# A fused Flamingo layer: attention heads written out in full, weight chunks in the first seven batches, norm rows stored ahead of the next context's load, outputs in five transfers

## The chip, the cores and the metric

The kernel runs on one core of a Trainium2 chip. Its engines work side by side, each through its own list of instructions in order: TensorE (PE; PEld is its weight load), VectorE (DVE), ScalarE (ACT), GpSimd (POOL), and SyncE (SP), which here only issues DMA transfers. Engines wait for each other on semaphores. The metric is the device time of one execution in microseconds (us); the median of three is told.

## The reference

```python
x = x + tanh(g_xattn) * xattn(layernorm(x), ctx)        # x: (8, 256, 256), ctx: (8, 1601, 128)
x = x + tanh(g_ffn) * ffn(layernorm(x))
# xattn, 16 heads of 128: q = rmsnorm(xn @ Wq) * gq;  k = rmsnorm(ctx @ Wk) * gk;  v = ctx @ Wv
#   softmax(q k^T / sqrt(128)) v, heads joined, @ Wo
# ffn: logits = x @ router_w.T; each token goes to its best of 8 experts, scaled by sigmoid(top logit):
#   routed = (up * silu(gate)) @ down_proj[e];  shared = (silu(x @ sg) * (x @ su)) @ sd;  sum of both
```

Everything is float32. The kernel splits each operand in a float16 high and low part and multiplies three times (`splits3`, L349 to L351).

## The kernel before

**Attention.** There are 8 batches of 16 heads, 128 heads in a row. One `period` per head and engine issues that engine's work of several heads at once, since each head is spread over six periods: query, query by keys, scores (into three PSUM banks), DVE's product of scores and key norms with a running maximum (`scaled`, L1448, tile sp), the exponent on ACT (L1191), its float16 high half on ACT (L1198, tile pq_hi), the low half on POOL (L677, for the first 128 queries) or DVE (L1469, for the others), four DMA transposes issued by SP (`turn_hi` L505, `turn_lo` L511, into pt_hi and pt_lo), the product with the context, and the projection. The pq tiles have one buffer for each half of the queries: ACT may write the next head's pq_hi only after the transposes of the last one have landed. SP also loads, for each head, one row of inverse key norms spread to all partitions (`load_rk`, L496, tile rk_bcast).

**The ring.** While a batch runs, the keys' norms of the next one are made: transposes of its context (C0 to C3), 52 key products K (four per tile of 128 rows) whose squares ACT makes (k_sq, L1141) and DVE sums (L1365), a Newton root on POOL (`key_norms`), transposes of the result (R0 to R3, copied by ACT into rkt, L1150), and `store_rk`, which writes the rows to DRAM. The table `RING` sets in which slot of which head each stands. Heads 13 to 15 of a batch and the whole last batch have no K work. For the first batch `EARLY_KEYS` and `SECOND_KEYS` spread this over periods -3 to 2; the rows of the first four heads are stored by `first_rk` in period -2.

**The loop.** `periods` runs periods -3 to 2 as straight code, then a loop of three turns of 32 periods (two batches; 3 to 98), then 99 to 130 as straight code. In the loop the numbers that semaphores are waited for, and some addresses, come from registers.

**Weights.** The feed-forward weights are split by POOL in chunks of 512 columns: load by DMA, cast (L666), subtract (L668), store by DMA (L670), load of the next (L658). `chunk_of` puts six chunks into heads 3 to 8 of each batch, and in the last batch six more, of the shared expert, into heads 9 to 14.

**Start.** In period -3 SP comes to the load of the second batch's context (`load_ctx`), which waits until POOL has split the first one (`ctx_low`, L724; ACT's part is L1158) in period -1; `first_rk` stands behind it on SP.

**Feed-forward.** Ten tiles of tokens through the shared expert (`shared`), during which the router's choice is made (DVE: `choose`, `token_scores`, `expert_tiles`, `token_slots`, `tile_owners`; PE: `logits`, `ranks`) and POOL scatters the tokens by expert (L773); 23 sorted tiles through the experts (`routed`); then the last six shared tiles, while POOL gathers the routed results (L779). DVE adds the gathered results to the tokens (`add_routed`, L1622) and the shared ones (`add_shared`, L1638); SP writes the 16 tiles out, one transfer each, in a loop (L599).

Of the kernel before, what the change touches and what calls it, by code (L numbers as in the profile page):

```python
# [31 lines left out]
ds = bass.ds  # L32

P = 128
# [46 lines left out]
def flamingo_layer(nc, x, ctx, g_xattn, g_ffn, Wq, Wk, Wv, Wo, gq, gk,  # L81
# [18 lines left out]
    LOGITS_AFTER, RANKS_AFTER = 1, 3  # L100
# [19 lines left out]
    SECOND_KEYS = ["", "", "K0 K1", "K2 K3", ""]  # L120
# [25 lines left out]
    for n in range(3):  # L146
        for slot in range(5):
            for step in (SECOND_KEYS if n == 1 else RING[n])[slot].split():
                kind, i = step[0], int(step[1:])
                EARLY_SLOTS[n][slot].append((1, "C", i) if kind == "C" else (1, "K", n - 1, i))  # L150
# [11 lines left out]
    with top:  # L162
# [284 lines left out]
        def periods(pairs, period):  # L447

            for n in range(-3, 3):
                period(n // H, n % H)  # L450
            with pairs as j:
                for n in range(3, 2 * H + 3):
                    period(Batch(j, n // H), n % H)
            for n in range(H * (B - 2) + 3, B * H + 3):
                period(n // H, n % H)

        @block.sync
        def _(sp):
# [81 lines left out]
            def period(b, h):  # L540
# [10 lines left out]
                if h == LOAD_AT and prepares(b + 2):  # L551
                    sp.wait_ge(ctx_lo_s, 3 * (b + 2))
                    sp.sem_inc(paced_sp, 1)
                    sp.wait_ge(k_ps, ctx_use(b + 1, 3).done)
                    sp.sem_inc(paced_sp, 1)
                    load_ctx(b + 2)
# [13 lines left out]
            periods(sp.Fori(0, B // 2 - 1), period)  # L570
# [26 lines left out]
            with sp.Fori(0, NT) as t:  # L597
                sp.wait_ge(f_done, t + 1)
                sp.dma_start(out.rearrange("b (t p) m -> p (b t) m", p=P)[:, ds(t, 1), :], x_all[:, ds(t, 1), :]  # L599
                             ).then_inc(st, 16)  # L600
            sp.wait_ge(st, 16 * NT)
# [3 lines left out]
        def _(pool):  # L605
# [37 lines left out]
            assert KT * F2 % CHUNK == 0 and CHUNK % DM == 0 and CHUNKS % 2 == 0 and 2 * CHUNKS <= H and E == B  # L643
# [83 lines left out]
            def chunk_of(b, h):  # L727

                if prepares(b) and 3 <= h < 3 + CHUNKS:
                    one = b if type(b) is int else b * 1  # L730
                    w = gate_up[ds(one, 1)]
                    return (one, h - 3, b * CHUNKS + h - 3), (w[:, :, 0:FF], w[:, :, FF:F2], down[ds(one, 1)])
                if is_batch(b, B - 1) and 3 + CHUNKS <= h < 3 + 2 * CHUNKS:
                    return (E, h - 3 - CHUNKS, b * CHUNKS + h - 3), (sh_gate, sh_up, sh_down)
                return None

            def period(b, h):
# [29 lines left out]
            periods(pool.Fori(0, B // 2 - 1), period)  # L767
# [16 lines left out]
        def _(pe):  # L784
# [195 lines left out]
            periods(pe.Fori(0, B // 2 - 1), period)  # L980
# [127 lines left out]
        def _(act):  # L1108
# [97 lines left out]
            def period(b, h):  # L1206
# [20 lines left out]
                if is_batch(b, -1) and h == H - 1:  # L1227
# [6 lines left out]
            periods(act.Fori(0, B // 2 - 1), period)  # L1234
# [74 lines left out]
        def _(dve):  # L1309
# [227 lines left out]
            periods(dve.Fori(0, B // 2 - 1), period)  # L1537
# [64 lines left out]
            def routing(t):  # L1602
# [4 lines left out]
                elif t == 2:  # L1607
                    token_scores()
                elif t == RANKS_AFTER:
# [5 lines left out]
            def add_routed(t):  # L1615
# [4 lines left out]
                else:  # L1620
# [25 lines left out]
            def tile(kind, i, t, u, more, more2):  # L1646
# [5 lines left out]
                if kind == "shared":  # L1652
                    add_shared(i, t)

            def experts(kind, count, first, i0, p0):
# [6 lines left out]
                if kind == "shared":  # L1662
                    for t in range(count):
# [3 lines left out]
                        elif t >= count - 2:  # L1667
                            for n in range(4 * (t + 2 - count), 4 * (t + 3 - count)):
# [11 lines left out]
            for t in range(8, NT):  # L1680
                add_routed(t)
# [27 lines left out]
```

## Time and profile before

| | |
|---|---|
| median of 3 runs | 2036.5 us (2035.79 to 2042.57) |
| the profiled execution: time, span | 2035.38 us, 2033.8 us |
| busy: PE, DVE, ACT, POOL | 92%, 73%, 67%, 49% |
| mean granted TensorE clock | 0.98 of full speed |
| start (before the first transposes) | 0 to 108 us |
| heads 0 to 111 (batches 0 to 6) | 108 to 1590 us |
| the last batch, to the first shared tile | 1590 to 1820 us |
| feed-forward | 1820 to 2034 us |

The span runs from the first to the last instruction; the time of an execution has a little around it. All transfers run on 16 DMA engines; a share above 1 in the windows' table means that transfers overlap on them. A line's waiting time says how long its engine stood idle just before that instruction and what released it. In the times of one POOL line (L677, once a head) the pace of the heads can be read: head n starts it at the time shown.

### The profile page before, as it was taken

To read this page: it belongs to the slowest core of one execution; us is meant where nothing else is said; L and a number is where in the kernel's file an instruction comes from. 1 tells how busy PE (TensorE), PEld (TensorE's weight loads), DVE (VectorE), ACT (ScalarE), POOL (GpSimd) and SP (SyncE) were. 2 spreads that over 40 slices of the span, in tenths; PEclk is the share of its full clock that TensorE was granted. 3 is DMA by queue.
4 is the path that set the end of the run, shared out by engine and by line. 5 is a ranking of instruction groups with operands and counts; after the bars stand their busy time and mean duration, and the time that the engine had idled before them with its cause. 6 is when DMAs were issued, how large, how long until landed. Compare 5 with 4: busy or idle time off the path is not lost.

```text
span 2033.8 us, 45792 instructions
## 1 busy us (share of the span) xinstructions
PE 1873.6 (92%) x13346; PEld 1302.6 (64%) x13346; DVE 1484.6 (73%) x3274; ACT 1353.2 (67%) x1970; POOL 1005.8 (49%) x1544
## 2 busy tenths in 40 slices
PE   6689999999999999999999999999999988778996
PEld 3356667666766666667676676677666755555663
DVE  4578877888778878887788788877887766764333
ACT  4577777777777777777777777777777755433331
POOL 3256554565456544655466446554656555513002
PEclk8899999999999999999999999999999989899998
DMA  5379999999999999999999999999999999975112
GB/s 182 108 160 233 207 188 217 224 217 196 222 209 223 180 226 217 227 178 236 192 237 196 202 222 224 197 213 212 230 217 170 234 221 221 215 189 230 53 49 89
DMA packets 929599, 399.73 MB, mean 197 GB/s; under 512 B 874928, under 2 KB 902720, under 8 KB 928192
## 3 DMA queue, kind: packets, MB, share of 16 engines
q1 hardware_dynamic: 919168, 364.18, 86.5%
q0 software_dynamic: 10176, 32.51, 5.5%
q8 instruction: 116, 1.90, 0.4%
q14 instruction: 139, 1.14, 0.2%
HBM read 153.30 MB, written 25.20 MB: 88 GB/s over the span
## 4 chain that ended last, share of the span: by engine, by line
PE 75%; issue 7%; SPq 6%; DVE 6%; DMA 2%; ACT 2%; POOL 2%; DVEq 0%; POOLq 0%; ACTq 0%
PE bank L349 16%; PE bank L350 15%; PE bank L351 15%; PE score_banks L349 8%; PE score_banks L351 8%; PE score_banks L350 8%; SPq L511 3%; SPq L505 2%; DVE sp L1448 2%; PE bank L903 1%; DMA rk_bcast<-keys_inverse_norms 1%; POOL pq_lo L677 1%; DVE ht_lo L1632 1%; DVE ssc L1365 1%; PE bank L1034 1%
## 5 line engine op out<-in xcount | busy, mean ns | idle before, releaser
L1448 DVE CUSTOM_DVE_ANT_0 sp<-score_banks,rk_bcast 128x802 f32<-128x802 f32 (+1 forms) x512 | 507.2, 991 | 267.2 <-PE score_banks L351 227.9
L677 POOL TENSOR_TENSOR pq_lo<-sp,pq_hi 128x1601 f16<-128x1601 f32 x128 | 414.8, 3241 | 535.4 <-ACT pq_hi L1198 535.4
L349 PE MATMUL bank<-pt_hi,ctx_hi 128*128 128x256 f16 (+1 forms) x1664 | 456.6, 274 | 25.3 <-issue 25.3
L351 PE MATMUL bank<-pt_hi,ctx_lo 128*128 128x256 f16 (+1 forms) x1664 | 456.2, 274 | 0.0
L350 PE MATMUL bank<-pt_lo,ctx_hi 128*128 128x256 f16 (+1 forms) x1664 | 456.1, 274 | 0.0
L1198 ACT ACTIVATE pq_hi<-sp 128x1601 f16<-128x1601 f32 x256 | 393.4, 1537 | 90.2 <-DMA pt_lo<-pq_lo 89.3
L1191 ACT ACTIVATE sp<-sp,nbias,rq 128x1601 f32<-128x1601 f32 x256 | 439.6, 1717 | 7.4 <-DVE nbias L1458 5.2
L1141 ACT ACTIVATE k_sq<-bank 128x512 f32<-128x512 f32 (+1 forms) x416 | 248.0, 597 | 293.6 <-PE bank L351 263.9
L349 PE MATMUL score_banks<-ctxt_hi,qp_hi 128*128 128x401 f16 (+1 forms) x1024 | 344.6, 337 | 52.4 <-DVE mx L1448 45.8
L350 PE MATMUL score_banks<-ctxt_lo,qp_hi 128*128 128x401 f16 (+1 forms) x1024 | 343.2, 335 | 0.0
L351 PE MATMUL score_banks<-ctxt_hi,qp_lo 128*128 128x401 f16 (+1 forms) x1024 | 343.1, 335 | 0.0
L1365 DVE TENSOR_REDUCE ssc<-k_sq 128x4 f32<-128x512 f32 (+1 forms) x416 | 279.8, 680 | 23.2 <-ACT k_sq L1141 22.2
L1469 DVE TENSOR_TENSOR pq_lo<-sp,pq_hi 128x1601 f16<-128x1601 f32 x128 | 240.2, 1876 | 35.3 <-ACT pq_hi L1198 35.1
L349 PEld LDWEIGHTS bank<-pt_hi,ctx_hi 128*128 128x128 f16 (+1 forms) x1664 | 166.9, 100 | 103.0 <-issue 32.3
L350 PEld LDWEIGHTS bank<-pt_lo,ctx_hi 128*128 128x128 f16 (+1 forms) x1664 | 163.7, 98 | 71.4 <-issue 0.9
L349 PE MATMUL bank<-wk_hi,ctxt_hi 128*128 128x512 f16 (+1 forms) x416 | 160.7, 386 | 27.3 <-DVE ctxt_lo L1371 23.2
L351 PEld LDWEIGHTS bank<-pt_hi,ctx_lo 128*128 128x128 f16 (+1 forms) x1664 | 163.4, 98 | 20.5
L349 PEld LDWEIGHTS score_banks<-ctxt_hi,qp_hi 128*128 128x128 f16 x1024 | 100.1, 98 | 98.1 <-DVE mx L1448 65.4
L350 PE MATMUL bank<-wk_lo,ctxt_hi 128*128 128x512 f16 (+1 forms) x416 | 160.3, 385 | 0.0
L351 PE MATMUL bank<-wk_hi,ctxt_lo 128*128 128x512 f16 (+1 forms) x416 | 160.0, 385 | 0.0
L351 PEld LDWEIGHTS score_banks<-ctxt_hi,qp_lo 128*128 128x128 f16 x1024 | 100.4, 98 | 75.8 <-issue 2.2
L350 PEld LDWEIGHTS score_banks<-ctxt_lo,qp_hi 128*128 128x128 f16 x1024 | 100.9, 99 | 27.1 <-issue 0.2
(277 smaller groups left out, 3155.1 us busy)
## 6 DMA issues: line engine op xcount, KB each, us to landing
rk_bcast<-keys_inverse_norms SPq DMA_DIRECT2D x128, 800.5 KB, 5.6
split_weights<-w POOLq DMA_DIRECT2D x54, 256.0 KB, 5.3
w<-split_weights SPq DMA_DIRECT2D x8, 1536.0 KB, 17.0
w_f<-_L_ffn_gate_up_proj_dram POOLq DMA_DIRECT2D x32, 256.0 KB, 5.9
ctx_f<-in_ctx_dram SPq DMA_DIRECT2D x8, 768.0 KB
pt_hi<-pq_hi SPq DMA_TRANSPOSE x256, 5.7
pt_lo<-pq_lo SPq DMA_TRANSPOSE x256, 5.1
w_f<-in_L_ffn_down_proj_dram POOLq DMA_DIRECT2D x16, 256.0 KB, 6.7
```

Source lines behind the costliest of these rows:

```text
L349: pe.matmul(ps, lhs[0], rhs[0], start=start, stop=False)
L350: pe.matmul(ps, lhs[0], rhs[1], start=False, stop=False)
L351: return pe.matmul(ps, lhs[1], rhs[0], start=False, stop=stop)
L505: sp.dma_start_transpose(pt_hi[:, u, q, :, :], pq_hi[q][:, :]).then_inc(pt_ld[u][q], 16)
L511: sp.dma_start_transpose(pt_lo[:, u, q, :, :], pq_lo[q][:, :]).then_inc(pt_ld[u][q], 16)
L677: pool.tensor_tensor(pq_lo[0][:, 0:KV], SP[u][0][:, :], pq_hi[0][:, 0:KV], ALU.subtract).then_inc(s_lo0, 1)
L1141: act.activation(k_sq[0:r, square_of(u), :], ps[0:r, :], ACT.Square).then_inc(k_free[u.bank], 1)
L1191: act.activation(SP[u][q][:, :], SP[u][q][:, :], ACT.Exp, bias=nbias[:, q:q + 1], scale=rq[:, q, h:h + 1], accum_out=psum_p[:, u, q:q + 1] ...
L1198: act.activation(pq_hi[q][:, 0:KV], SP[u][q][:, :], ACT.Copy).then_inc(s_hi, 1)
L1365: dve.tensor_reduce(ssk[0:r, t, i * 4:(i + 1) * 4], k_sq[0:r, square_of(u), :].rearrange("p (h d) -> p h d", h=4), X, ALU.add).then_inc(kn ...
L1448: dve.tensor_tensor_reduce(two(SP[u][q]), ps, two(RK[u]), 1.0, NEG, ALU.mult, ALU.max, mx2[:, q, j % 2:j % 2 + 1]).then_inc(s_scd, 1)
L1469: dve.tensor_tensor(pq_lo[1][:, 0:KV], SP[u][1][:, :], pq_hi[1][:, 0:KV], ALU.subtract).then_inc(s_lo1, 1)
```

## The change

`periods` issues all 134 periods as straight code. The chunks are numbered through, eight to a batch (heads 3 to 10) for six batches, six in the seventh, and none in the last. In the start ACT's and POOL's split of the first context moves from period -1 to -3 (on POOL ahead of the split of Wq's second half, which moves from -2 to -3), the load of the second context moves on SP behind `first_rk`, and the first transposes of that context move from period 0 to 1. In the feed-forward `ranks`, `expert_tiles` and `token_slots` come one shared tile earlier (and `tile_owners` with them); twelve of the sixteen `add_routed` move behind the third, fourth and fifth of the last shared tiles, the last four ahead of the last `add_shared`; the outputs go out in five transfers (4, 4, 4, 3 and 1 tiles).

```diff
-    LOGITS_AFTER, RANKS_AFTER = 1, 3
+    LOGITS_AFTER, RANKS_AFTER = 1, 2
...
-    SECOND_KEYS = ["", "", "K0 K1", "K2 K3", ""]
+    SECOND_KEYS = ["C0", "", "K0 K1", "K2 K3", ""]
...
-            for step in (SECOND_KEYS if n == 1 else RING[n])[slot].split():
+            for step in ([""] * 5, SECOND_KEYS, RING[2])[n][slot].split():
...
-            for n in range(-3, 3):
-                period(n // H, n % H)
-            with pairs as j:
-                for n in range(3, 2 * H + 3):
-                    period(Batch(j, n // H), n % H)
-            for n in range(H * (B - 2) + 3, B * H + 3):
+            for n in range(-3, B * H + 3):
                 period(n // H, n % H)
...
-                if h == LOAD_AT and prepares(b + 2):
+                if (h == LOAD_AT if n is None or n >= 0 else n == -1) and prepares(b + 2):
...
-            with sp.Fori(0, NT) as t:
-                sp.wait_ge(f_done, t + 1)
-                sp.dma_start(out...[:, ds(t, 1), :], x_all[:, ds(t, 1), :]).then_inc(st, 16)
+            parts = [slice(0, 4), slice(4, 8), slice(8, 12), slice(12, NT - 1), slice(NT - 1, NT)]
+            for part in parts:
+                if part.stop < NT:
+                    sp.wait_ge(f_done, part.stop)
+                else:
+                    sp.wait_ge(f_acc, NT + NS + 1)
+                sp.dma_start(out...[:, part, :], x_all[:, part, :]).then_inc(st, 16)
...
+            PER_BATCH = -(-(E + 1) * CHUNKS // (B - 1))
...
             def chunk_of(b, h):
+                n = b * PER_BATCH + h - 3
+                if not (prepares(b) and 3 <= h < 3 + PER_BATCH and n < (E + 1) * CHUNKS):
+                    return None
+                e, c = n // CHUNKS, n % CHUNKS
...
-                if is_batch(b, -1) and h == H - 2:
-                    split_wq(1)
-                if is_batch(b, -1) and h == H - 1:
+                if is_batch(b, -1) and h == H - 3:
                     for i, k in enumerate(SPLIT_AT):
                         ctx_low(0, i, k)
+                    split_wq(1)
...
-                if is_batch(b, -1) and h == H - 1:
+                if is_batch(b, -1) and h == H - 3:
                     for k in SPLIT_AT:
                         ctx_high(0, k)
...
-                elif t == 2:
+                elif t == RANKS_AFTER:
                     token_scores()
-                elif t == RANKS_AFTER:
                     expert_tiles()
                     token_slots()
...
                 if kind == "shared":
+                    if t == NT - 1:
+                        for n in range(NT - 4, NT):
+                            add_routed(n)
+                        dve.wait_ge(f_done, NT)
                     add_shared(i, t)
...
-                        elif t >= count - 2:
-                            for n in range(4 * (t + 2 - count), 4 * (t + 3 - count)):
+                        elif 2 <= t < count - 1:
+                            for n in range(4 * (t - 2), 4 * (t - 1)):
                                 add_routed(n)
...
-            for t in range(8, NT):
-                add_routed(t)
```

In the start, SP's list before has the second context's load (ctx_f) ahead of the store of the first norm rows (rkt to keys_inverse_norms) and of their spreading (rk_bcast).

```order
L460 DMA ctx_f<-in_ctx_dram 128x12x128 [waits ctx_lo_done,ring_ps]
L462 DMA ctx_f<-in_ctx_dram 65x128
L530 DMA keys_inverse_norms<-rkt 4x1601 [waits ring_free1,ring_free0]
L496 DMA rk_bcast<-keys_inverse_norms 128x1601 [waits wsplit,rk_stored]
L536 DMA sorted_tokens<-pt_hi 128x23x256 [waits consts_done]
L505 DMA_TRANSPOSE pt_hi<-pq_hi 128x13x128 [waits wsplit,pv_done,p_hi_done]
```

The same place of the changed kernel:

```order
L525 DMA keys_inverse_norms<-rkt 4x1601 [waits ring_free1,ring_free0]
L491 DMA rk_bcast<-keys_inverse_norms 128x1601 [waits wsplit,rk_stored]
L531 DMA sorted_tokens<-pt_hi 128x23x256 [waits consts_done]
L455 DMA ctx_f<-in_ctx_dram 128x12x128 [waits wsplit,ctx_lo_done,ring_ps]
L457 DMA ctx_f<-in_ctx_dram 65x128
L500 DMA_TRANSPOSE pt_hi<-pq_hi 128x13x128 [waits pv_done,p_hi_done]
```

The store no longer has the wait for the split context (ctx_lo_done) in front of it; the load, with that wait, now stands between the clearing of sorted_tokens and the first transpose.

On POOL, in the last batch before, each head's low half (pq_lo) is followed by one chunk: cast, subtract, store and load of the next.

```order
L677 TENSOR_TENSOR pq_lo<-sp,pq_hi 128x1601
L717 TENSOR_TENSOR rden<-rden,g 128x2
L666 CAST w<-w_f 128x512
L668 TENSOR_TENSOR w<-w_f,w 128x512
L670 DMA split_weights<-w 256x1x512
L658 DMA w_f<-in_L_ffn_shared_up_w_dram 128x512
L677 TENSOR_TENSOR pq_lo<-sp,pq_hi 128x1601
```

The same place of the changed kernel, where rs is the root of the query norms:

```order
L676 TENSOR_TENSOR pq_lo<-sp,pq_hi 128x1601
L716 TENSOR_TENSOR rden<-rden,g 128x2
L676 TENSOR_TENSOR pq_lo<-sp,pq_hi 128x1601
L716 TENSOR_TENSOR rden<-rden,g 128x2
L366 TENSOR_SCALAR rs<-rs 128x4
```

The twelve casts, subtractions, stores and loads of the last batch are gone from there.

At the end of the program DVE before adds the last shared tile (from the bank) and after it twelve routed tiles (from ys_in).

```order
L1638 SCALAR_TENSOR_TENSOR x_all<-bank,gates,x_all 128x256
L1622 SCALAR_TENSOR_TENSOR x_all<-ys_in,gates,x_all 128x256 x4
L1632 TENSOR_TENSOR ht_lo<-bank,ht_hi 128x512
L1638 SCALAR_TENSOR_TENSOR x_all<-bank,gates,x_all 128x256
L1622 SCALAR_TENSOR_TENSOR x_all<-ys_in,gates,x_all 128x256 x12
```

The same place of the changed kernel:

```order
L1635 SCALAR_TENSOR_TENSOR x_all<-bank,gates,x_all 128x256
L1619 SCALAR_TENSOR_TENSOR x_all<-ys_in,gates,x_all 128x256 x4
L1629 TENSOR_TENSOR ht_lo<-bank,ht_hi 128x512
L1619 SCALAR_TENSOR_TENSOR x_all<-ys_in,gates,x_all 128x256 x4
L1635 SCALAR_TENSOR_TENSOR x_all<-bank,gates,x_all 128x256
```

The last addition is now that of the last shared tile, and no routed one stands behind it.

## Rows read from the trace of the kernel before

**Rows 1.** Windows: us, busy time (and instructions) of each engine, clock, DMA share, GB/s.

```profile
core 0: us, PE busy (x) PEld busy (x) DVE busy (x) ACT busy (x) POOL busy (x), PEclk, DMA share, GB/s
1623.00:1791.00 168.00, 135.11 (x946) 95.03 (x947) 118.94 (x280) 92.00 (x113) 93.06 (x126) 0.91 1.16 218
746.00:956.00 210.00, 204.26 (x1502) 145.69 (x1501) 169.73 (x377) 157.31 (x225) 118.31 (x182) 1.00 1.03 214
```

**Rows 2.** SP's longest wait in batch 3 (746 to 956 us): total, times, longest.

```profile
SPq L502 <- PE bank L351: 26.2, 12, 5.4
```

**Rows 3.** SP's longest wait in the last batch (1599 to 1790 us).

```profile
SPq L504 <- ACT pq_hi L1198: 1.6, 4, 0.6
```

**Rows 4.** POOL's timeline, L677 of heads 32, 48, 64, 96, 109, 112, 115, 127.

```profile
532.17 3.24 POOL L677 TENSOR_TENSOR pq_lo<-sp,pq_hi 128x1601 f16<-128x1601 f32 x1 [8.01 <-ACT pq_hi L1198]
...
746.26 3.24 POOL L677 TENSOR_TENSOR pq_lo<-sp,pq_hi 128x1601 f16<-128x1601 f32 x1 [8.29 <-ACT pq_hi L1198]
...
956.23 3.24 POOL L677 TENSOR_TENSOR pq_lo<-sp,pq_hi 128x1601 f16<-128x1601 f32 x1 [8.10 <-ACT pq_hi L1198]
...
1380.47 3.24 POOL L677 TENSOR_TENSOR pq_lo<-sp,pq_hi 128x1601 f16<-128x1601 f32 x1 [8.12 <-ACT pq_hi L1198]
...
1557.08 3.24 POOL L677 TENSOR_TENSOR pq_lo<-sp,pq_hi 128x1601 f16<-128x1601 f32 x1
...
1590.48 3.23 POOL L677 TENSOR_TENSOR pq_lo<-sp,pq_hi 128x1601 f16<-128x1601 f32 x1 [8.35 <-ACT pq_hi L1198]
...
1623.37 3.23 POOL L677 TENSOR_TENSOR pq_lo<-sp,pq_hi 128x1601 f16<-128x1601 f32 x1 [1.27 <-ACT pq_hi L1198]
...
1791.14 3.21 POOL L677 TENSOR_TENSOR pq_lo<-sp,pq_hi 128x1601 f16<-128x1601 f32 x1 [6.98 <-ACT pq_hi L1198]
```

**Rows 5.** POOL's timeline, L677 of batch 3's heads 3 to 6, 9 and 10.

```profile
785.12 3.23 POOL L677 TENSOR_TENSOR pq_lo<-sp,pq_hi 128x1601 f16<-128x1601 f32 x1 [2.54 <-ACT pq_hi L1198]
...
798.48 3.23 POOL L677 TENSOR_TENSOR pq_lo<-sp,pq_hi 128x1601 f16<-128x1601 f32 x1 [6.23 <-ACT pq_hi L1198]
...
812.75 3.24 POOL L677 TENSOR_TENSOR pq_lo<-sp,pq_hi 128x1601 f16<-128x1601 f32 x1 [1.15 <-ACT pq_hi L1198]
...
825.68 3.23 POOL L677 TENSOR_TENSOR pq_lo<-sp,pq_hi 128x1601 f16<-128x1601 f32 x1 [4.21 <-ACT pq_hi L1198]
...
866.04 3.23 POOL L677 TENSOR_TENSOR pq_lo<-sp,pq_hi 128x1601 f16<-128x1601 f32 x1 [1.59 <-ACT pq_hi L1198]
...
878.96 3.23 POOL L677 TENSOR_TENSOR pq_lo<-sp,pq_hi 128x1601 f16<-128x1601 f32 x1 [2.48 <-ACT pq_hi L1198]
```

**Rows 6.** The start: timelines of DVE, ACT and SP.

```profile
76.60 0.69 DVE L1365 TENSOR_REDUCE ssc<-k_sq 128x4 f32<-128x512 f32 x1 [0.25 <-ACT k_sq L1141]
91.68 0.99 DVE L1448 CUSTOM_DVE_ANT_0 sp<-score_banks,rk_bcast 128x802 f32<-128x802 f32 x1 [14.39 <-DMA rk_bcast<-keys_inverse_norms]
...
54.85 0.69 ACT L1150 ACTIVATE rkt<-bank 4x512 f32<-4x512 f32 x2 [0.26 <-PE bank L850]
...
76.47 1.76 ACT L1158 ACTIVATE ctx_hi<-ctx_f 128x768 f16<-128x768 f32 x3
...
82.50 0.27 SPq L530 DMA_DIRECT2D keys_inverse_norms<-rkt  x1
```

**Rows 7.** PE's timeline at the loop's first return (head 35).

```profile
562.12 0.34 PE L349 MATMUL score_banks<-ctxt_hi,qp_hi 128*128 128x400 f16 x1 [2.24 <-issue]
```

**Rows 8.** PE's timeline where the routed tiles begin.

```profile
1875.84 0.41 PE L1050 MATMUL bank<-ident,xs_in 128*128 128x128 f32 x2 [1.49 <-issue]
```

**Rows 9.** The end: timelines of SP and DVE.

```profile
2016.93 15.14 SPq L599 DMA_DIRECT2D out_dram<-x_all  x16
...
2020.93 0.48 DVE L1638 SCALAR_TENSOR_TENSOR x_all<-bank,gates,x_all 128x256 f32<-128x256 f32 x1 [2.44 <-PE bank L351]
2021.34 4.83 DVE L1622 SCALAR_TENSOR_TENSOR x_all<-ys_in,gates,x_all 128x256 f32<-128x256 f32 x12
```

**Rows 10.** The page's DMA queues that fetch instructions: packets, MB, share.

```profile
q8 instruction: 116, 1.90, 0.4%
q14 instruction: 139, 1.14, 0.2%
```

More of the change, by code:

```diff
@@ L445, in score_pair, with periods @@
             return s_banks[:, j % 2:j % 2 + 2, 0:cn], slice(c0, c0 + 2 * cn), cn
-        def periods(pairs, period):
-            for n in range(-3, 3):
-                period(n // H, n % H)
-            with pairs as j:
-                for n in range(3, 2 * H + 3):
-                    period(Batch(j, n // H), n % H)
-            for n in range(H * (B - 2) + 3, B * H + 3):
+        def periods(period):
+            for n in range(-3, B * H + 3):
                 period(n // H, n % H)
@@ L569, in load_router @@
                 sp.dma_start(rw, router_w).then_inc(f_small, 16)
-            periods(sp.Fori(0, B // 2 - 1), period)
+            periods(period)
             w16_rows = w16_dram.rearrange("(e p) c -> p e c", p=P)
@@ L596, in _ @@
                 tile_io(j, j % 4, more=j + 4 < NS)
-            with sp.Fori(0, NT) as t:
-                sp.wait_ge(f_done, t + 1)
-                sp.dma_start(out.rearrange("b (t p) m -> p (b t) m", p=P)[:, ds(t, 1), :], x_all[:, ds(t, 1), :]
-                             ).then_inc(st, 16)
-            sp.wait_ge(st, 16 * NT)
+            parts = [slice(0, 4), slice(4, 8), slice(8, 12), slice(12, NT - 1), slice(NT - 1, NT)]
[4 more added lines that the diff above has]
+                    sp.wait_ge(f_acc, NT + NS + 1)
+                sp.dma_start(out.rearrange("b (t p) m -> p (b t) m", p=P)[:, part, :], x_all[:, part, :]).then_inc(st, 16)
+            sp.wait_ge(st, 16 * len(parts))
         @block.gpsimd
@@ L641, in split_wq @@
                     pool.tensor_tensor(wq_lo[:, k, cols], stage_wq[s][k], wq_hi[:, k, cols], ALU.subtract).then_inc(w_split, 1)
-            assert KT * F2 % CHUNK == 0 and CHUNK % DM == 0 and CHUNKS % 2 == 0 and 2 * CHUNKS <= H and E == B
+            assert KT * F2 % CHUNK == 0 and CHUNK % DM == 0 and CHUNKS % 2 == 0
+            PER_BATCH = -(-(E + 1) * CHUNKS // (B - 1))
             def load_weights(gate, up, down_w, c, n):
@@ L727, in chunk_of @@
             def chunk_of(b, h):
[L729 to L735, printed above, removed]
+                n = b * PER_BATCH + h - 3
+                if not (prepares(b) and 3 <= h < 3 + PER_BATCH and n < (E + 1) * CHUNKS):
+                    return None
+                e, c = n // CHUNKS, n % CHUNKS
+                if e == E:
+                    return (E, c, n), (sh_gate, sh_up, sh_down)
+                return (e, c, n), (gate_up[ds(e, 1)][:, :, 0:FF], gate_up[ds(e, 1)][:, :, FF:F2], down[ds(e, 1)])
             def period(b, h):
@@ L766, in _ @@
             key_norms(0, 0)
-            periods(pool.Fori(0, B // 2 - 1), period)
+            periods(period)
             pool.wait_ge(f_zero, 16)
@@ L978, in period @@
                     value_out_weights(*((0, 4) if h == H - 3 else (4, 8)))
-            periods(pe.Fori(0, B // 2 - 1), period)
+            periods(period)
             def logits():
@@ L1232, in period @@
                         token_hi(g, bank[g % 2])
-            periods(act.Fori(0, B // 2 - 1), period)
+            periods(period)
             def silu_of(i, u):
@@ L1535, in period @@
                         token_lo(g, bank[g % 2])
-            periods(dve.Fori(0, B // 2 - 1), period)
+            periods(period)
             chain = Chain(dve, f_chain)
@@ L1619, in add_routed @@
                     dve.wait_ge(f_acc, t + 2)
-                else:
+                elif t < NT - 1:
                     dve.wait_ge(f_acc, t + NS + 2)
```

## The prediction, made before the changed kernel ran

> **What bounds the kernel now.** I read the page first (TensorE busy 92% of the span), then the windows by stage, then each stage's waits and timelines, because a change in a stage is worth what ends last there. In batch 3, which stands for the first seven, PE works 204.26 of 210 us at full clock: PE is the bound, and DVE (169.73), ACT (157.31) and POOL (118.31) have room [rows 1]. The DMA share there is 1.03, so the transfers too are dense, but SP, which issues the transposes, stands idle for PE for 26.2 us of the batch: it is ahead of PE by about 1.6 us a head [rows 2]. The last batch is another matter. From head 115 to 127 PE works only 135.11 of 168 us, its granted clock is down to 0.91 (a mean over 2.4 GHz with some stretches at 1.2), the DMA share is 1.16, and SP's longest sum of waits is 1.6 us: it issues back to back [rows 1, 3]. So the transfers bound that batch, and what stands on POOL beside the heads there is a chunk each. Outside the heads there are the start, where DVE stands 14.39 us for the norm rows [rows 6], and the end, where SP still issues outputs after DVE's last addition [rows 9].
>
> The profiled execution took 2035.38 us, with a span of 2033.8; the median of the runs shown is 2036.5, so 1.1 above it. The sum is made against 2035.38.
>
> **The last batch loses its twelve chunks: -33.** Head 115 starts POOL's L677 at 1623.37 and head 127 at 1791.14: 167.77 us for twelve heads, 13.98 each, one chunk in each. Heads 109 to 115 have neither chunk nor K work: 1557.08 to 1623.37 is 66.29 for six, 11.05 each [rows 4]. At that pace twelve heads take 132.6, a gain of 35.2. I take 2 off, because DVE, busy 118.94 us in these heads (9.9 each), is then close to the pace and has work there that heads 109 to 115 lack (the tokens' layer norm). Bounds: no K-less head should be slower than batch 3's head 9, which has K work and no chunk, 12.92 (866.04 to 878.96) [rows 5], so at least 12 x (13.98 - 12.92) = 12.7; and PE's busy time at full clock is 135.11 x 0.91 = 123, so at most 45.
>
> **The twelve chunks that move into heads 9 and 10 of batches 0 to 5: +2.** Head 5 of batch 3 has a chunk and took 812.75 to 825.68 = 12.93; head 9 has none, and took 12.92; both hold one split of the next context and K work. Head 3, with a chunk, took 13.36 [rows 5]. So a chunk costs 0 to 0.44 us in a head that PE bounds, 0 to 6 for twelve. It is covered by SP's 26.2 us [rows 2] for the transfers, and by DVE, ACT and POOL's free time for the work. The cover is thinnest on POOL at head 10, where L677 comes 2.48 us after POOL ran dry [rows 5]: a cast and a subtraction there may run over it, but only late pq_lo costs, and its transposes are the second pair on SP. I take 2.
>
> **Heads in full: -6.5.** At the loop's returns PE stands still: at the first, 2.24 us idle that no engine released [rows 7], and there are two returns, so 4.5. Another reading is the length of a batch: batch 2, with a return in it, took 746.26 - 532.17 = 214.09; batch 3 took 209.97, and batch 6, already straight code, 1590.48 - 1380.47 = 210.01 [rows 4]. So 4.1 for a batch with a return, 8.2 for the two, and 9 is my upper end. I take 6.5 between 4.5 and 9. Straight code brings no gain inside a turn, by batches 3 and 6. By the Trainium skill ("Advanced Engine Details and Errata", Sequencer and Instruction Queues) an unconditional branch takes about 51 ns and a compare with a branch about 108: by that page two returns would be an estimated 0.3 us. The measured 2.24 a return speaks against counting the branch alone.
>
> **Norm rows ahead of the context's load: -12.** The first four heads' rows are copied into rkt by ACT at 54.85 + 0.69 = 55.5, but SP stores them only at 82.50, since the load ahead of them on its list waits for the first context's split, of which ACT's part runs at 76.47. DVE's first product starts at 91.68, 9.18 after the store [rows 6]. Now ACT's three copies (1.76 in all) stand ahead of rkt: about 57.3, store at once, rows there at 66.5. DVE then isn't held by them but by its own list, which is free at 76.60 + 0.69 = 77.29, shifted by the 1.76 to 79.05. The gain is 91.68 - 79.05 = 12.6. Up to 3 us of it may be PE work that ran under the stall and now runs after it; up to 2 more may come because PE does not stand idle. Bounds 9 to 15; I take 12. What else moves: POOL's split of Wq's second half and the context comes earlier, into time before the products in which POOL too waited for them. SP's queue is reordered: the store, the spreading and the clearing of sorted_tokens now pass the context's load, which the first transposes then queue behind. That load goes out once ACT and POOL have split the first context, in the same early period, so at about 66 us, well ahead of the first transposes at 95 or later; if POOL were so late with ctx_low that the load waited beyond that, the transposes and with them the heads would wait for it one for one.
>
> **Routing one tile earlier: -0.6.** PE stands 1.49 us where the routed tiles begin, for the sorted tokens [rows 8]. With the ranks a shared tile (about 4 us, by my reading of ten in that stage) earlier the scatter and the loads come earlier, and the wait goes; DVE's longer list in one tile may take 0.9 of that back. Bounds 0 to -1.5.
>
> **The end: -9.8.** SP's sixteen issues take 15.14 us, 0.95 each, and end at 2016.93 + 15.14 = 2032.07; the span ends at 2033.8, 1.7 later. DVE's last shared addition ends at 2020.93 + 0.48 = 2021.41, the twelve routed ones after it take 4.83 [rows 9]. Now four of the routed tiles each go behind three earlier tiles, four transfers lie under the last tiles' products, and only one issue of one tile follows 2021.41: 2021.4 + 0.95 + 1.7 = 2024.0, 9.8 less. If a transfer issues in a third of the time it is 2023.5; if the gathers were late for a group of four, the DVE additions (0.4 each) would delay the last tile by at most 12 x 0.4 = 4.8. Bounds -5 to -10.3.
>
> Sum: -33 + 2 - 6.5 - 12 - 0.6 - 9.8 = -59.9, so 2035.4 - 59.9 = 1975.5 for a like execution, and 1976.5 (rounded from 1976.6) with the 1.1 of the median. The ends seldom fall together, and the weak end of the first term, -12.7, is far from its nearest row, so the likeliest's own range is 1964 to 1990.
>
> **Rivals.** *The chunks only move.* If the twelve chunks cost in their new heads what they seem to cost in the last batch, 13.98 - 11.05 = 2.9 each, or if the last batch is slow for its own transposes and not for the chunks, the first term is gone: -59.9 + 33 = -27, 2009. For it: DMA share 1.03 in batch 3 leaves little room [rows 1]. Against: head 5 with a chunk is as long as head 9 without [rows 5], and heads 109 to 115 run at 11.05 without chunks [rows 4]. The Trainium skill ("DMA: Bandwidth & Descriptors", Issuing engines are not separate DMA queues) says that transfers from all issuing engines end on the same 16 engines and interleave; that speaks for this rival, and the trace agrees with the sharing (shares above 1) but not, by heads 5 and 9, with the price. Chance 0.10.
>
> *The start gives nothing.* The product no longer waits for its rows, but the K work and the query norms of the first heads are then late, or the context's load holds the transposes: -12 becomes 0, 1988. For it: the second context's first transposes and K work already are spread over the same periods. Against: DVE is the engine that waited, and its own list ends at 77.29 [rows 6]. Chance 0.10.
>
> *Straight code runs short of instructions (slower).* In place of 32 heads walked three times, the list holds 96. If an engine must then wait for its next instructions once a head, as PE does at a return, 2.24 [rows 7], that is 96 x 2.24 = 215, 2190. It decides from (2036.5 - 1976.5) / 96 = 0.63 us a head. For it: the heads in full make PE's list a good deal longer. Against: batch 6 is straight code and as fast as batch 3, 210.0 both [rows 4]; and the queues that fetch instructions already moved 3.04 MB in 255 packets at shares of 0.4% and 0.2% [rows 10], so the loop's turns are fetched again too. Chance 0.04.
>
> **How the numbers follow.** Forecast 0.76, the rivals 0.10, 0.10 and 0.04. A measurement of this kernel tells a difference from no change at about 0.3%, 6 us. The first three cases are faster by far more, which leaves 0.95 for faster, 0.01 for no change (several terms failing together) and 0.04 for slower. The second rival lies in the likeliest's own range; of the forecast's 0.76 some 0.06 lies outside it. Widening to 1962 below and 1994 above takes in smaller terms in the start and the end, and leaves out the first rival and the third, 0.14, and about 0.05 of the rest.
>
> **What would show it.** Last batch: L677 of heads 115 to 127 at about 11 us each, clock back near 1.00, SP with waits again; if it stays near 14, the first term is wrong and the transposes bound that batch by themselves. Batches 0 to 5: 210 each, heads 9 and 10 as before; if these are 2 or 3 us longer, the first rival. Heads 35 and 67: no 2.24 idle; idle time put down to "issue" spread over many heads would be the third. Start: the store right after rkt at about 57, DVE's first product at about 79; if it still waits, what for tells the second rival. Routed tiles: no wait ahead of the first one. End: the last addition a shared one, one output issue behind it, the span's end 2.6 us later. The forecast is wrong if a batch among the first seven grows by more than 5 us, or if the last gains less than 20.

## The result, and the profile after

The changed kernel took 1985.56 us (median of four runs, 1976.85 to 1986.67) beside 2037.62 of the kernel before: 0.9731 of its time, interval 0.9699 to 0.9764. Timed twice more beside other kernels on other occasions, it was 0.9696 (0.9667 to 0.9725) and 0.9691 (0.9650 to 0.9733). By the medians beside it that is 52, 63 and 63 us faster; 59.9 had been summed. The profiled execution took 1986.67, with a span of 1984.6.

By stage, against [rows 4] and the starts of the stages before: head 0 comes 18.0 us earlier (89.9 for 107.9), heads 0 to 111 take 1484.4 in place of 1482.6, heads 112 to 114 0.5 less, heads 115 to 127 142.5 in place of 167.8, head 127 to the first routed tile 87.7 in place of 84.7, and from there to the end 147.7 in place of 158.0. The 84.7 belongs to that one execution: the other twelve profiles of this study, those with nothing changed in that stretch among them, have 85.3 to 89.0.

The last batch first. The windows of the changed kernel (columns as in [rows 1]): batch 3, then heads 115 to 122, then heads 123 to 126.

```profile
core 0: us, PE busy (x) PEld busy (x) DVE busy (x) ACT busy (x) POOL busy (x), PEclk, DMA share, GB/s
726.40:936.40 210.00, 202.26 (x1467) 142.97 (x1466) 166.79 (x370) 154.44 (x221) 123.90 (x190) 0.99 1.05 216
1606.70:1693.70 87.00, 84.60 (x658) 62.84 (x658) 71.95 (x171) 62.81 (x80) 42.10 (x60) 1.00 1.15 233
1693.70:1749.20 55.50, 44.17 (x291) 30.68 (x291) 42.65 (x110) 29.47 (x32) 15.90 (x20) 0.88 0.87 178
```

Eight heads run at 10.9 each with PE at work all but 2.4 of 87 us: that is better than the 11.05 assumed. The DMA share is still 1.15, at 233 GB/s for 218, so the share alone doesn't tell a stretch that the transfers hold up from one that they don't. By rate and time a head moves 2.5 MB in place of 3.1, and PE's waits for late transposes are gone. Before, PE stood still for them four times in these twelve heads, 2.5 to 4.6 us each; the first of them, in PE's and SP's timelines of the kernel before:

```profile
1632.06 0.37 PE L349 MATMUL bank<-pt_hi,ctx_hi 128*128 128x256 f16 x1 [4.58 <-issue]
...
1621.24 4.13 SPq L511 DMA_TRANSPOSE pt_lo<-pq_lo  x1
```

The profile puts the wait down to "issue", but this transpose landed 10.6 us after its issue, 0.2 ahead of the product that needs it. In heads 115 to 122 of the changed kernel PE has no idle time above 1.3. The last four heads take 13.9 each with PE idle a fifth of the time, the clock down and the transfers slack (0.87): something else bounds them. DVE's and PE's timelines at the first of these heads show what:

```profile
1694.67 0.21 DVE L1456 TENSOR_SCALAR nbias<-mx,rq 128x1 f32<-128x1 f32 x1
1694.80 1.03 DVE L1382 BATCH_NORM_AGGREGATE mv<-stats 128x2 f32<-128x6 f32 x14
1695.87 1.12 DVE L1400 TENSOR_SCALAR lnr<-mv 128x14 f32<-128x14 f32 x1
...
1699.10 0.17 DVE L360 SCALAR_TENSOR_TENSOR lnr<-lnr 128x14 f32<-128x14 f32 x1
1699.49 0.99 DVE L1446 CUSTOM_DVE_ANT_0 sp<-score_banks,rk_bcast 128x802 f32<-128x802 f32 x1 [0.21 <-DVE lnr L360]
```

```profile
1700.55 0.51 PE L349 MATMUL score_banks<-ctxt_hi,qp_hi 128*128 128x400 f16 x1 [3.83 <-DVE mx L1446]
1700.85 0.54 PE L350 MATMUL score_banks<-ctxt_lo,qp_hi 128*128 128x400 f16 x1
```

DVE runs the tokens' layer norm (mv, then twelve small steps on lnr) in one piece, 4.7 us from 1694.80 to 1699.49, ahead of the next head's product sp; PE has no free score bank and stands 3.83 us. Its products then take 0.51 and 0.54 in place of 0.34: the clock has gone from 2.4 to 1.2 GHz (a window of these microseconds, columns as above):

```profile
1700.50:1706.00 5.50, 5.45 (x23) 3.36 (x24) 3.83 (x8) 1.81 (x2) 0.00 (x0) 0.50 0.97 234
```

The next three heads have a lump of four xn each (3.0, 3.1 and 1.4 us), and PE waits there too. PE's idle times ahead of score_banks there are 3.83, 2.85, 3.20 and 1.44.

The start (timelines of ACT, SP and DVE; before: [rows 6]):

```profile
48.86 1.76 ACT L1156 ACTIVATE ctx_hi<-ctx_f 128x768 f16<-128x768 f32 x3
...
51.83 0.69 ACT L1148 ACTIVATE rkt<-bank 4x512 f32<-4x512 f32 x2 [0.26 <-PE bank L848]
...
52.61 0.27 SPq L525 DMA_DIRECT2D keys_inverse_norms<-rkt  x1
...
73.58 0.69 DVE L1363 TENSOR_REDUCE ssc<-k_sq 128x4 f32<-128x512 f32 x1 [0.26 <-ACT k_sq L1139]
74.23 0.99 DVE L1446 CUSTOM_DVE_ANT_0 sp<-score_banks,rk_bcast 128x802 f32<-128x802 f32 x1
```

The store goes out right behind rkt, and DVE goes from its last sum to the first product without a wait. The end (SP and DVE; before: [rows 9]):

```profile
1969.38 13.49 SPq L598 DMA_DIRECT2D out_dram<-x_all  x5
...
1979.23 1.67 DVE L1619 SCALAR_TENSOR_TENSOR x_all<-ys_in,gates,x_all 128x256 f32<-128x256 f32 x4
1982.02 0.48 DVE L1635 SCALAR_TENSOR_TENSOR x_all<-bank,gates,x_all 128x256 f32<-128x256 f32 x1 [1.12 <-PE bank L351]
```

The last addition is the shared one; the span ends 2.1 us behind it (2.6 were forecast).

In the heads between, two things balance. PE's idle of 2.24 at the returns [rows 7] is gone, but PE's timeline has three new places at which it stood for a transpose that landed late (pt_lo, issued by SP at 575.13, 924.14 and 1347.79, landed 10.6, 7.4 and 7.1 us later, each time 0.2 ahead of the product shown):

```profile
585.92 0.27 PE L349 MATMUL bank<-pt_hi,ctx_hi 128*128 128x256 f16 x1 [2.17 <-issue]
...
587.16 0.42 PE L349 MATMUL bank<-pt_hi,ctx_hi 128*128 128x256 f16 x1
...
931.70 0.37 PE L349 MATMUL bank<-pt_hi,ctx_hi 128*128 128x256 f16 x1 [2.00 <-issue]
...
932.29 0.42 PE L349 MATMUL bank<-pt_hi,ctx_hi 128*128 128x256 f16 x1
...
1355.13 0.37 PE L349 MATMUL bank<-pt_hi,ctx_hi 128*128 128x256 f16 x1 [1.90 <-issue]
...
1355.73 0.42 PE L349 MATMUL bank<-pt_hi,ctx_hi 128*128 128x256 f16 x1
```

Each time the same product then takes 0.42 in place of 0.27, the lower clock again (granted 0.50 from 587.1 to 590.4), and the head is 3 to 4 us longer. Heads 9 and 10, which now hold chunks, take 12.9 and 14.4 in batch 3, where before they took 12.9 and 14.2; head 11 is 0.3 shorter there (15.4 for 15.7), so nothing is lost.

Last, the routed tiles' start (SP and PE; before: [rows 8]):

```profile
1827.49 1.77 SPq L579 DMA_DIRECT2D xs_in<-sorted_tokens  x4
...
1836.88 0.41 PE L1048 MATMUL bank<-ident,xs_in 128*128 128x128 f32 x2 [1.52 <-issue]
```

The loads are now issued 9.4 us ahead of PE's first use; before it was 4.7 (1871.16 to 1875.84). All four had landed by 1831.1, 5.8 us ahead of that use. The wait is the same.

### The profile page after: what moved, and what is told of

Its sections match the earlier page's. It is cut to its first block, busy times and chain, and to the rows that moved or that the text cites. A ratio compares the mean times of both kernels' runs of the same rounds, so it can differ in the third digit from the quotient of the medians.

```text
span 1984.6 us, 41320 instructions
## 1 busy us (share of the span) xinstructions
PE 1870.0 (94%) x13346; PEld 1304.8 (66%) x13346; DVE 1479.6 (75%) x3274; ACT 1356.0 (68%) x1970; POOL 1009.9 (51%) x1544
## 3 DMA queue, kind: packets, MB, share of 16 engines
q1 hardware_dynamic: 918992, 364.18, 87.7%
## 4 chain that ended last, share of the span: by engine, by line
PE 79%; DVE 7%; issue 5%; POOL 4%; ACT 2%; SPq 2%; DMA 1%; DVEq 0%; POOLq 0%; ACTq 0%
PE bank L349 17%; PE bank L350 16%; PE bank L351 16%; PE score_banks L349 9%; PE score_banks L351 8%; PE score_banks L350 8%; DVE sp L1446 3%; POOL pq_lo L676 2%; PE bank L901 1%; ACT pq_hi L1196 1%; SPq L506 1%; DVE ht_lo L1629 1%; DVE ssc L1363 1%; PE bank L1032 1%; DMA rk_bcast<-keys_inverse_norms 1%
## 5 line engine op out<-in xcount | busy, mean ns | idle before, releaser
L349 PE MATMUL bank<-pt_hi,ctx_hi 128*128 128x256 f16 (+1 forms) x1664 | 457.3, 275 | 11.2 <-issue 10.8
L1467 DVE TENSOR_TENSOR pq_lo<-sp,pq_hi 128x1601 f16<-128x1601 f32 x128 | 240.0, 1875 | 16.9 <-ACT pq_hi L1196 16.8
L350 PEld LDWEIGHTS bank<-pt_lo,ctx_hi 128*128 128x128 f16 (+1 forms) x1664 | 164.0, 99 | 71.7 <-issue 1.0
L351 PEld LDWEIGHTS bank<-pt_hi,ctx_lo 128*128 128x128 f16 (+1 forms) x1664 | 163.7, 98 | 20.7
```

The source lines that it names most:

```text
L349: pe.matmul(ps, lhs[0], rhs[0], start=start, stop=False)
L350: pe.matmul(ps, lhs[0], rhs[1], start=False, stop=False)
L351: return pe.matmul(ps, lhs[1], rhs[0], start=False, stop=stop)
L1467: dve.tensor_tensor(pq_lo[1][:, 0:KV], SP[u][1][:, :], pq_hi[1][:, 0:KV], ALU.subtract).then_inc(s_lo1, 1)
```

## The experiments

Starts of L677 (another line number in other kernels) give the heads' lengths; the sums of them below are worked out so. Ratios are to the kernel before, on the same chip.

**The chunks put back** (e1_chunks_back), in straight code:

```diff
-                n = b * PER_BATCH + h - 3
+                if prepares(b) and 3 <= h < 3 + CHUNKS:
+                    return (b, h - 3, b * CHUNKS + h - 3), ...
+                if is_batch(b, B - 1) and 3 + CHUNKS <= h < 3 + 2 * CHUNKS:
+                    return (E, h - 3 - CHUNKS, b * CHUNKS + h - 3), ...
```

> The changed kernel with the chunks where they were: heads 3 to 8 of each batch and, in the last batch, 9 to 14. Theory (the chunks were the price of the last batch and cost nothing in heads 9 and 10): heads 115 to 127 take 165 to 170 us again instead of 142.5, heads 9 and 10 of batches 0 to 5 stay at 12.9 and 14.1, the whole is 22 to 28 slower than the changed kernel, 2005 to 2012. Rival (the chunks only move): what the last batch loses the six batches get back, 1978 to 1990.

Measured: 2003.96 us, 0.9824 (0.9761 to 0.9886), against 0.969 to 0.973 with the chunks moved: 19 to 27 us. POOL's timeline, heads 115, 123 and 127:

```profile
1600.06 3.23 POOL L675 TENSOR_TENSOR pq_lo<-sp,pq_hi 128x1601 f16<-128x1601 f32 x1 [0.86 <-ACT pq_hi L1194]
...
1704.50 3.23 POOL L675 TENSOR_TENSOR pq_lo<-sp,pq_hi 128x1601 f16<-128x1601 f32 x1 [6.25 <-ACT pq_hi L1194]
...
1763.67 3.23 POOL L675 TENSOR_TENSOR pq_lo<-sp,pq_hi 128x1601 f16<-128x1601 f32 x1 [7.50 <-ACT pq_hi L1194]
```

163.6 us for the twelve heads; heads 9 and 10 of batches 0 to 5 at 12.9 and 14.1, as with chunks in them where nothing is late. The theory holds and the rival falls, but of the twelve heads' loss the chunks make 17 us in the first eight (104.4 for 87.1) and only 4 in the last four (59.2 for 55.4).

**Only the heads in full** (e2_straight_only): the kernel before, with

```diff
-            for n in range(-3, 3): ...
-            with pairs as j: ...
-            for n in range(H * (B - 2) + 3, B * H + 3): ...
+            for n in range(-3, B * H + 3):
+                period(n // H, n % H)
```

> The kernel before with nothing but its heads written out in full. Theory (a return costs the 2.24 idle seen there and little more): no such idle at heads 35 and 67, 4 to 5 faster, 2031 to 2033. Rival 1 (a return costs a batch 4.1, as the batches' lengths said): 8 faster. Rival 2 (straight code waits for its instructions): same or slower, with idle time put down to issue spread over the heads.

Measured: 2026.67 beside 2043.11, 0.9914 (0.9888 to 0.9941): 12 to 23 us. Faster than either theory allowed. Lengths in us from the L677 starts of six profiles:

| kernel | loop | heads 1 to 12 of batches 2, 4 (with a return) | heads 13 to 15 of batches 0, 2, 4 | of 1, 3, 5 |
|---|---|---|---|---|
| before | yes | 166.6, 166.7 | 35.1, 34.6, 34.8 | 32.6, 32.9, 33.3 |
| new start only | yes | 170.0, 173.2 | 35.5, 34.8, 34.9 | 33.1, 33.7, 33.7 |
| new end only | yes | 167.4, 169.2 | 35.3, 35.5, 35.0 | 33.4, 33.7, 34.1 |
| heads in full only | no | 163.8, 164.6 | 32.4, 32.9, 33.6 | 33.1, 33.8, 36.5 |
| chunks put back | no | 163.8, 164.0 | 33.1, 32.6, 34.1 | 33.6, 33.8, 33.3 |
| changed | no | 167.8, 163.7 | 32.6, 33.3, 33.5 | 32.6, 36.9, 36.2 |

The returns fall into heads 34 and 66. In four of six these took 15.3 to 15.4, in straight code 13.0: the idle time of 2.24 and little more. In the other two the granted clock was 0.50 for some 3 us behind the return, and they took 17.0 and 17.4. That is 3.0 a return in the mean, 6 for two. Most of the rest that batches 2 and 4 lose with the loop is a late transpose: 6.4 of the 173.2 lie in head 72, six heads behind the return, where PE stood 3.09 us for it. And heads 13 to 15 in the first batch of a turn take 35.0 in the loop and 33.2 in all ten profiles without it, 5.5 for three turns, while those in the second batch are 0.5 longer without it. Why the first batch of a turn is slow there and the second is not stays open; SP leaves a median of 0.21 to 0.24 us between two issues in both batches of the loop and 0.11 to 0.19 in straight code, so that alone doesn't tell them apart.

Heads 2 to 111 as a whole took 1462.7 in the mean of the three profiles with the loop (1455.1 to 1468.2) and 1451.1 in ten without (1445.8 to 1455.6): 12. That straight code gains 12 to 23 is shown by the runs of e2; where it gains rests on these means. The profile of e2 by itself doesn't show it: heads 2 to 111 took 1455.6 there beside 1455.1 in the one profile of the kernel before, with two late transposes among them (2.40 and 3.08 idle), and most of what it gained on that profile was in heads 115 to 127 (157.5 for 167.8), where both kernels are straight code.

**Only the start** (e3_start_only): the kernel before with the diff's lines on SECOND_KEYS, load_ctx, ctx_low, split_wq and ctx_high.

> The kernel before with nothing but the new start (norm rows stored ahead of the second context's load, first context split early). Theory: of the 18 us by which head 0 came earlier in the changed kernel's profile, about 13 are the wait for the norm rows and 4 to 5 belong to a faster run of the first 36 us, before anything that was moved; head 0's L677 at 90 to 96, the whole 12 to 14 faster, 2022 to 2025. Rival: all 18 are the change's, 2018 to 2019.

Measured: 2029.23, 0.9942 (0.9917 to 0.9966), 7 to 17 us. Head 0 came at 90.6. In ten profiles with the new start head 0 comes at 89.9 to 96.9 (mean 92.3), in three with the old one at 104.2 to 107.9 (mean 106.2): 14. Counted from POOL's first step on the key norms, which stands ahead of all that moved, it is 59.5 in place of 71.7: 12. So 12 to 14 is the change's, and head 1 gives 1 of it back (12.0 to 12.8 for 9.9 to 12.5). The other 4 of the 18 were in the two profiled executions: the granted clock over the first 55 us was 0.91 before and 0.94 after, and that first step of POOL came at 35.86 and 31.74. The theory holds.

**Only the end** (e4_end_only): the kernel before with the diff's lines on parts, add_routed and add_shared.

> The kernel before with nothing but the new end (routed additions ahead of the last shared one, outputs in five transfers). Theory: one output issue behind the last addition, 9 to 10.5 faster, 2026 to 2028. Rival (the additions that now stand between the last tiles delay TensorE's products there): 5 to 7 faster, with idle time ahead of the last tiles' products.

Measured: 2030.95, 0.9939 (0.9912 to 0.9967). From the first routed tile to the end 147.9 us, before 158.0, after 147.7. In the ten profiles with the new end it is 147.5 to 149.7, in the three with the old one 157.8 to 159.3: 10 by the means. PE's idle ahead of the last tile's products is 2.32 or 2.33 in all of them, old and new. The theory holds.

**The changed kernel again** (a2_after_again, a3_after_third), to see which heads are late.

> The changed kernel once more, unchanged. Theory (the 4.0, 4.0 and 3.0 lost at head 5 of batch 2 and at the ends of batches 3 and 5 are late transposes of that one execution, not the new code): other heads are late in this profile, the heads 1 to 111 take 1455 to 1468 us, executions scatter by 10 us. Rival (the new places of the chunks make these heads late): the same three heads are late again by the same amounts.

> The changed kernel beside the other three on one chip, for the comparison. Expected 1976 to 1987.

Measured: 1979.0 (1976.18 to 1983.52) and 1981.97 (1974.27 to 1986.67). Heads 1 to 111 took 1459.0 and 1461.8 in the two profiles, 1468.0 in the first. Head 5 of batch 2 took 13.3 and 12.9 in place of 16.9, the end of batch 3 34.2 and 33.8 in place of 36.9. So by how much a head is late, and whether, changes with the execution. Where it happens is not chance alone: in f6_spread_again, which has the chunks in the same places, the same three heads are late again (1.94, 2.06 and 1.92 idle), and in e8_earlier_context head 5 of batch 2 is (2.29 idle). In the five profiles with the chunks in their old places (before, e1 to e4) that head takes 12.9 each time, in e7_twelve_left_out 14.0. So that the chunks' new places have a part in it, as the rival says, is not ruled out; over heads 0 to 111 as a whole they cost nothing that can be told (e7 below). The late transpose at the end of batch 5 is in every profile of this kernel (1.90, 1.56 and 1.92 idle). That one is not the moved chunks': it is there without them too (2.40 in e2_straight_only, 1.68 in e7_twelve_left_out). It came in eight of ten profiles without the loop and in none of three with it.

**Routing back** (e5_routing_back): RANKS_AFTER 3, token_scores at 2, the rest as changed.

> The changed kernel with ranks, expert_tiles and token_slots where they were, one shared tile later. Theory (TensorE waits at the first routed tile for the bank that the last shared addition frees, not for the sorted tokens, so nothing was to be had): idle ahead of the first routed tile 1.4 to 1.5 as before, from the first shared tile's transposes to the first routed one 51 to 52.7, no difference in the whole (within 3). Rival (the move helped): 0.6 to 1.5 slower, a longer wait ahead of the first routed tile.

Measured: 1984.16 beside 1979.0, 0.9714 (0.9685 to 0.9742) beside 0.9696 (0.9667 to 0.9725). That is 5 slower by the medians where within 3 was expected; the intervals overlap. The wait ahead of the first routed tile is 1.51, and the stage 52.6, as in the changed kernel beside it (1.48, 52.7); the profile's extra time is in heads far ahead of the routing. By this stage the theory that nothing was to be had holds. That PE waits for the bank was not shown: the idle is 1.48 to 1.53 in every profile of this study, whichever kernel. PE's program reads the tiles' experts into registers at that place (owners_of_tiles), which would fit; it wasn't tried.

**The layer norm spread** (e6_spread_norm, f6_spread_again): the same instructions, one at a time from a list.

```diff
+            LAST_FIRST, LAST_AT = 3, ("T1", "L", "T2", "T3")
+            def last_batch(h, step):
+                if LAST_FIRST <= h < H and step in LAST_AT and LAST:
+                    LAST.pop(0)()
...
+                    if is_batch(b, B - 1):
+                        last_batch(h, step)
```

> The changed kernel with the tokens' layer norm of the last batch spread out: its statistics, its chain of eleven small steps and its fourteen xn, one instruction at a time ahead of the score products and of pq_lo in heads 3 to 15, instead of in lumps at the ends of heads 4 to 15. Same work. Theory (heads 123 to 126 take 55.4 us because lumps of 4.7 and 3.0 us stand ahead of DVE's next score product, TensorE idles 2.9 to 3.8 and its clock then falls): no idle above 1.5 there, those heads 43 to 47, the whole 8 to 12 faster than the changed kernel. Rival (DVE has no room in those heads, the work itself is the price): the first eight heads get longer by what the last four gain, no difference.

> The spread layer norm once more beside the changed kernel. Theory (heads 123 to 126 gain 9 to 12): heads 123 to 126 at 43 again, 6 to 12 faster than the changed kernel beside it. Rival (the whole gains only the 2 to 3 us seen in the first timing, since the heads ahead lose the rest): the first eight of the last heads or the stretch behind head 127 are longer than in the changed kernel.

Measured: 1976.40 beside 1979.0 of the changed kernel the first time, 1970.64 (1966.15 to 1972.87) beside 1981.97 (1974.27 to 1986.67) the second; 0.9682 (0.9654 to 0.9709) and 0.9633 (0.9594 to 0.9672). POOL's timeline in the second, heads 115, 123 and 127, and DVE's in head 122:

```profile
1603.67 3.23 POOL L676 TENSOR_TENSOR pq_lo<-sp,pq_hi 128x1601 f16<-128x1601 f32 x1 [1.77 <-ACT pq_hi L1196]
...
1690.63 3.24 POOL L676 TENSOR_TENSOR pq_lo<-sp,pq_hi 128x1601 f16<-128x1601 f32 x1 [1.75 <-ACT pq_hi L1196]
...
1733.20 3.23 POOL L676 TENSOR_TENSOR pq_lo<-sp,pq_hi 128x1601 f16<-128x1601 f32 x1 [6.71 <-ACT pq_hi L1196]
```

```profile
1685.51 0.40 DVE L1405 TENSOR_SCALAR xn<-x_all,mv,lnr 128x256 f32<-128x256 f32 x1
1685.83 1.82 DVE L1467 TENSOR_TENSOR pq_lo<-sp,pq_hi 128x1601 f16<-128x1601 f32 x1
1687.57 0.41 DVE L1428 TENSOR_TENSOR q_lo<-bank,q_hi 128x256 f16<-128x256 f32 x1
1687.90 0.40 DVE L1405 TENSOR_SCALAR xn<-x_all,mv,lnr 128x256 f32<-128x256 f32 x1
1688.22 0.98 DVE L1446 CUSTOM_DVE_ANT_0 sp<-score_banks,rk_bcast 128x802 f32<-128x802 f32 x1
```

The last four heads take 42.6 in place of 52.4 to 55.4, and the first eight 87.0, no longer than in the changed kernel (86.2 to 87.2), where they hold the statistics alone: DVE had the room. No idle above 1.1 is left on PE in these heads. 129.5 for the twelve heads is under the 132.6 that the first step had used. So the lumps were the price, not the work. What the whole gained was 2.6 the first time and 11.3 the second; in the first profile late transposes in batches 2 and 4 took some 7 back.

**Twelve chunks left out** (e7_twelve_left_out): PER_BATCH = CHUNKS, and only the first 42 chunks, so that the split weights of the eighth expert and of the shared one are left out.

> The changed kernel without the twelve chunks that were moved: six in heads 3 to 8 of batches 0 to 6, none elsewhere; the eighth expert's and the shared expert's split weights are left out (the first expert's are loaded in their place). Theory (a chunk costs nothing in a head that TensorE bounds): heads 9 and 10 of batches 0 to 5 at 12.9 and 14.1 as with chunks, the whole within 4 of the changed kernel. Rival (each pays 0.3 to 0.5, or makes transposes late): 4 to 10 faster, fewer late transposes in batches 0 to 5.

Measured: 1978.31 (1976.27 to 1988.29), 0.9676 (0.9636 to 0.9716), beside 1981.97, 0.9691 (0.9650 to 0.9733). Heads 9 and 10 take 12.9 and 14.1 without chunks too, and late transposes come all the same (head 5 of batch 3 took 19.7, with 4.07 idle). Where nothing is late, the chunks' price in these heads is 0 to the tenth. But of the 84 such heads in the seven profiles with the chunks there, eight were late, by 0.3 to 4.4, together 1.5 us an execution; of the 72 in the six profiles without, one was, by 0.4. Heads 0 to 111 in straight code took 1479.0 in the mean with the chunks and 1480.9 in three profiles without, so the stage doesn't show a price, and the whole can't tell less than 4.

**The context's load one head earlier** (e8_earlier_context), on top of the spread layer norm: LOAD_AT 12 for 13, the last rows' split at 10 for 12.

> The spread layer norm, and the load of the context after next issued one head earlier (head 12 in place of 13; the last rows' split at head 10 in place of 12). Theory (heads 13 to 15, which have no key work, run at the pace of the transfers, and the 800 KB of this load stand ahead of their transposes on SP): heads 13 to 15 of a batch take 31 to 32.5 us in place of 33 to 34, fewer late transposes there, 4 to 10 faster than the spread layer norm alone. Rival (TensorE's own work is the pace there): heads 13 to 15 unchanged, no difference.

Measured: 1966.43 (1964.25 to 1979.27), 0.9625 (0.9582 to 0.9668), beside 1970.64: the best kernel of the study by its median, but its interval covers the other's, and one run of six was at 1979. Heads 13 to 15 took 32.1 to 33.7, not the 31 to 32.5 expected; head 12 became 0.5 shorter (13.8 to 14.2 for 14.3 to 14.8) and head 13 as much longer (11.3 to 11.7 for 10.8 to 11.2), so heads 14 and 15 by themselves came to 20.7 to 22.0. The late transpose at the end of batch 5 is not in this profile. Whether the load is its cause was not settled.

## Why the prediction was right, and where its steps were not

The whole came out near the forecast (1985.6 the first time, 1979.0 and 1982.0 later, for 1976.5) because errors of opposite sign cancelled: that the number fits is in part luck.

| step | forecast | measured | from |
|---|---|---|---|
| last batch, heads 115 to 127 | -33 | -22 | 163.5 in five profiles with the chunks there (157.5 to 167.8), 141.0 in five without (138.5 to 142.5) |
| twelve more chunks in heads 9 and 10 | +2 | 0 to 1.5 | 12.9 and 14.1 in e1, e7 and changed, and the heads that were late |
| heads in full | -6.5 | -12 by stage, -12 to -23 by the whole | heads 2 to 111 of thirteen profiles, and e2 |
| start | -12 | -11 to -13 | head 0's start and head 1, thirteen profiles |
| routing | -0.6 | 0 | e5 |
| end | -9.8 | -10 | e4 and thirteen profiles |
| sum | -59.9 | -54 to -57 by stage | the whole: -52, -63, -63 |

- *Last batch.* The mechanism was right: chunks on a batch that late transposes held up, and next to nothing of it in heads that PE bounds. The term "I take 2 off, because DVE ... has work there" failed in its size: it took the layer norm by DVE's busy time, which had room, instead of by its place. Without chunks the last four heads take 10 to 13 us more than with the norm spread. The trace of before had it already: there too PE waited for DVE's mx in heads 123 to 126 (4.10, 2.86, 3.23 and 2.66), and DVE's timeline has the same lump from 1733.58 to 1738.54.
- *Heads in full.* "Straight code brings no gain inside a turn, by batches 3 and 6" was the step that failed: batch 3 is the second batch of its turn, and the first ones lose 2 us in heads 13 to 15. And a return costs its idle and, in two of six seen, a stretch at the lower clock. By the branch times of the Trainium skill ("Advanced Engine Details and Errata", Sequencer and Instruction Queues) an estimate for two returns is 0.3 us; the trace has 3.0 in the mean for each, and the runs of e2 show 12 to 23 for the loop as a whole.
- *Start.* Right, by its own waits. DVE ended its sums at 74.27 where 79.05 had been forecast, but 4 of these 5 us are the execution's. From POOL's first step on the key norms to the end of the sums it took 42.5 to 45.0 in ten profiles with the new start and 41.1 to 41.4 in three with the old one: the sums were shifted by some 3 in the mean, a little more than the 1.76 forecast.
- *Routing.* The wait at the first routed tile was laid to the sorted tokens on the strength of "issue". Doubling the lead of the loads did not change it, and they had landed 5.8 us ahead; what PE waits for there stays open.
- *Rivals.* The chunks' price of the last batch did not move with them (e1, e7); what a chunk costs in its new head is next to nothing, late heads apart. The start's gain was not taken back. Straight code did not run short of instructions: the queues that fetch them moved 207 packets and 2.59 MB, fewer than before [rows 10].

## What to carry to other kernels

An engine's room is told by where its work stands, not by its busy share: 4.7 us in one piece ahead of an instruction that TensorE waits for cost 3.8 us and then the clock, and the same work in pieces of 0.2 to 0.4 us cost nothing. Move transfers out of stretches that the transfers bound into stretches that another engine bounds; there they cost next to nothing. Take a loop's price from a run without it, or at least from every batch of a turn, not from the idle time at its return alone.

## What was not expected of the hardware

A wait of about 2 us on TensorE was followed by products at 0.42 in place of 0.27 us in the three places shown, so a late transpose cost 3 to 4 us there, up to twice its wait. It was not always so: at head 5 of batch 2 a wait of 2.17 made the head 4.0 longer in the first profile of the changed kernel, while waits of 1.94 (f6) and 2.29 (e8) at the same head left the granted clock at 1.00 and made it 2.1 and 2.5 longer. What tells these cases apart was not shown. The executions of one kernel differ by up to 12 us (1974.27 to 1986.67 for the changed one beside the same kernels), and their profiles by late transposes, in part at other heads; that these make the whole of the scatter was not shown. It is a fifth of what the change is worth, so the routing and the moved chunks could be told by stage times alone.
